# One wait in place of four before the first score row, and hand-overs that wait at the operation itself

## The chip, the cores and the metric
The kernel runs on one core of a Trainium2 chip. The metric is the time on the device in microseconds. One execution of the kernel before was taken by the hardware profiler.

## The reference
The kernel computes a chain of four residual layers on x, 8 sequences of 128 tokens with 512 features, in fp32: x + L0(x) (a quantised weight with a LoRA term), then + L1 (a weight with a LoRA adapter chosen per sequence), then + L2, attention, and last + L3 (a linear layer with a signed term). The change lies in L2 alone. There, for sequence b and group g of 8 (4 query heads and one key head each, head size 128):

- q, k and v are x times Wq, Wk and Wv; q and k are normalised by their root mean square (with a weight) and turned by the rotary angles.
- 512 keys and values come from a paged cache (16 pages of 32 per sequence, given by a block table), and the 128 new ones are put behind them: 640 keys.
- scores = q k^T / sqrt(128), with the cache's keys from the sequence's length onwards masked out; softmax; times the values; and the heads' outputs times Wo are summed into x.

## The kernel before, in words
L0 and L1 come first, and L3 last; between them `attention` does its work as 64 stages (`STEPS`), one for each pair of a group and a sequence. All engines have an instruction list written out by hand: `steps` calls `turn(n, p, outs, ends, works, begins)` of each engine. A turn mixes parts of four stages: it begins stage n + 1 (projections of k, v and q, rotation, transposes), works on stage n (scores and softmax), ends stage n - 1 (transposes of the probabilities, times the values) and adds stage n - 2 into the result. Turns 2 to 61 are two turns in a hardware loop that runs 30 times, in which n is a register's value; the turns before and after are written out, with constants.

fp32 products are made of fp32r parts: each operand is split into a rounded high part (`xH`, `kH`, `qH`, `ptH`, made by ACT as a copy) and the rest (`xL`, `kL`, `qL`, `ptL`, made by DVE in `rest`, line 411), and `passes` (line 61) issues three matmuls for a product. A matmul shows in the trace as a weight load (PEld) and a MATMUL (PE).

The order of PE's work in a turn: score(0), transposes of part 1 of the probabilities, `project_kv` (needs `sums_ok`, DVE's q_sums of the stage just begun, since it writes the same buffer p_q), half of the output projection, score(1), its other half, score(2), transposes of part 2, score(3), `project_q`, then times_values and the other transposes in turn, with the new keys' transpose (line 587) and the queries' transposes (line 596) in between, and last the transposes of part 0 of stage n's probabilities. Behind them stands score(0) of the next turn.

score(0) needs `kH`, `kL`, `qH` and the first 128 columns of `qL`. DVE writes them at the end of a turn in this order: kL of the cache (`cache_lo`), kL of the new keys (`k_lo`), qL of head 0 (`q_lo0`), qL of heads 1 to 3 (`q_lo`), then q_sums (line 497). PE waits for `q_lo0`, `cache_lo`, `k_lo` and, for the scores' buffer, `exp_done` (lines 513 to 520).

SP issues the loads: `load_pages` two stages ahead (waits for `cache_lo` and `v_lo` before it overwrites `k_raw` and `v_raw`), `load_weights` (waits for `w_lo`, which POOL's line 301 sets) and 16 gathers of pages three stages ahead.

Of the kernel before, what the change touches and what calls it, by code (L numbers as in the profile page):

```python
# [13 lines left out]
P = 128  # L14
# [8 lines left out]
CACHE = NPAGE * PAGE  # L23
KT = CACHE // P
KEYS = CACHE + P
# [65 lines left out]
def attention(nc, acc, xTs, qA, qB, kA, kB, ident, key_no, late_from, pages, wH, wL, wr, wall, kv_cache,  # L91
# [8 lines left out]
    with ctx:  # L100
# [6 lines left out]
        def sem(name):  # L107
# [56 lines left out]

        x_lo, q_lo0 = sem("x_lo"), sem("q_lo0")
        row_max_ok, bias_ok, pt_lo, inv_ok = (sem(x) for x in ("row_max_ok", "bias_ok", "pt_lo", "inv_ok"))
        o_lo, q_parts, sums_ok, cache_lo, q_lo, k_lo, added = (sem(x) for x in (
            "o_lo", "q_parts", "sums_ok", "cache_lo", "q_lo", "k_lo", "added"))

# [3 lines left out]
            "k_mean_ok", "k_inv_ok", "q_mean_ok", "q_inv_ok", "k_ready", "q_ready", "const_ok"))  # L173
        act_passed, pool_passed, dve_passed = sem("act_passed"), sem("pool_passed"), sem("dve_passed")

# [28 lines left out]
        def _(sp):  # L204
            copy_pages = page_copier(nc, sp, pages, kv_cache, gathered, pages_copied)

            def load_pages(m, p, slot, times):

                wait(sp, cache_lo, m - 1)
                wait(sp, v_lo, m - 1)  # L210
                sp.wait_ge(pages_copied[slot], 16 * NPAGE * times)
                sp.dma_start(k_raw[p][:, :].rearrange("d (j s) -> d j s", j=NPAGE),
                             gathered[slot, 0, :].rearrange("(j d s) -> d j s", j=NPAGE, d=P)).then_inc(kv_in[p], 16)
                sp.dma_start(v_raw[p][:, :, :],
                             gathered[slot, 1, :].rearrange("(t k d) -> k t d", t=KT, k=P)).then_inc(kv_in[p], 16)
# [27 lines left out]
        def _(pool):  # L243
# [8 lines left out]
            def turn(n, p, outs, ends, works, begins):  # L252
# [11 lines left out]
                if works:  # L264

                    if outs:
                        hold(pool, pool_passed, pv_done, (n - 1) * JT)
                    hold(pool, pool_passed, kv_in[p], 32 * (n // 2 + 1))
                    rounded(vH[p][:, KT, :], kv[p][:, 1, :]).then_inc(v_hi, 1)
                    rounded(vH[p][:, 0:KT, :], v_raw[p][:, :, :]).then_inc(v_hi, 1)  # L270
                    hold(pool, pool_passed, v_hi, (n + 1) * 2)
                    Gp.tensor_tensor(vL[p][:, KT, :], kv[p][:, 1, :], vH[p][:, KT, :].bitcast(FP32), ALU.subtract)
                    Gp.tensor_tensor(vL[p][:, 0:KT, :], v_raw[p][:, :, :], vH[p][:, 0:KT, :].bitcast(FP32),
                                     ALU.subtract).then_inc(v_lo, 1)
                if begins:
# [5 lines left out]
                    Gp.tensor_scalar(k_mean[:, :], k_sum[:, :], 1.0 / P, EPS, ALU.mult, ALU.add).then_inc(k_mean_ok, 1)  # L281
                    hold(pool, pool_passed, k_turned, m)
                    Gp.tensor_tensor(k_u[:, :], kv[q][:, 0, :], a, ALU.mult).then_inc(k_parts, 1)
                    Gp.tensor_tensor(k_w[:, 0:64], kv[q][:, 0, 64:P], b_[:, 0:64], ALU.mult).then_inc(k_parts, 1)
                    Gp.tensor_tensor(k_w[:, 64:P], kv[q][:, 0, 0:64], b_[:, 64:P], ALU.mult).then_inc(k_parts, 1)
                    hold(pool, pool_passed, k_mean_ok, m + 1)
                    Gp.tensor_tensor(k_inv[:, :], k_mean[:, :], halves[:, 0:1], ALU.pow).then_inc(k_inv_ok, 1)
                    hold(pool, pool_passed, k_parts, (m + 1) * 3)
                    Gp.tensor_tensor(k_u[:, :], k_u[:, :], k_w[:, :], ALU.add).then_inc(k_added, 1)
                    hold(pool, pool_passed, k_added, m + 1)  # L290
                    hold(pool, pool_passed, k_inv_ok, m + 1)
                    Gp.tensor_scalar(k_rot[:, :], k_u[:, :], k_inv[:, 0:1], 1.0, ALU.mult, ALU.mult
                                     ).then_inc(k_ready, 1)
                if works:
                    normalise(0)
                    normalise(1)

                    if not isinstance(n, int) or n < STEPS - 2:
                        at = bass.ds(((n + LEAD) % (2 * CHUNKS)) * CHUNK, CHUNK)
                        hold(pool, pool_passed, w_hi, n + 1)  # L300
                        Gp.tensor_tensor(wL[:, at], wr[:, :], wH[:, at].bitcast(FP32), ALU.subtract).then_inc(w_lo, 1)
                    normalise(2)
                if begins:

                    hold(pool, pool_passed, q_parts, m + 1)
                    Gp.tensor_tensor(q_u[:, :, :], q_u[:, :, :], q_w[:, :, :], ALU.add).then_inc(q_ready, 1)  # L306
                if works:
                    normalise(3)
                if begins:

                    hold(pool, pool_passed, sums_ok, m + 1)
                    Gp.tensor_scalar(q_mean[:, :], q_sums[:, :], 1.0, P * EPS, ALU.mult, ALU.add).then_inc(q_mean_ok, 1)  # L312
                    hold(pool, pool_passed, q_mean_ok, m + 1)
                    Gp.tensor_tensor(q_inv[q][:, :], q_mean[:, :], halves[:, :], ALU.pow).then_inc(q_inv_ok, 1)
# [4 lines left out]
        def _(act):  # L319
            A = nc.scalar  # L320
            def place_row(m, parity):

                hold(act, act_passed, q_done, m - 1)
                A.copy(xH[parity][:, :, :], xTs[:, :, bass.ds((m % B) * P, P)]).then_inc(x_hi, 1)

            def turn(n, p, outs, ends, works, begins):
# [34 lines left out]
                if works:  # L362
                    soft(1)
                    if not isinstance(n, int) or n < STEPS - 2:

                        at = bass.ds(((n + LEAD) % (2 * CHUNKS)) * CHUNK, CHUNK)
                        hold(act, act_passed, w_in, 16 * (n + 1))
                        A.copy(wH[:, at], wr[:, :]).then_inc(w_hi, 1)
# [9 lines left out]
                if begins:  # L378

                    hold(act, act_passed, kv_in[q], 32 * (m // 2 + 1))  # L380
                    wait(act, scored, m * R)
# [24 lines left out]
        def _(dve):  # L406
# [11 lines left out]
            def turn(n, p, outs, ends, works, begins):  # L418
# [8 lines left out]
                def masked_max(h):  # L427
# [6 lines left out]
                    if h == 0:  # L434
                        hold(dve, dve_passed, q_inv_ok, n + 1)
                    dve.wait_ge(row_max_ok, n * R + h + 1)
# [7 lines left out]
                if works:  # L444
                    hold(dve, dve_passed, late_ok, n + 1)
                    masked_max(0)
# [40 lines left out]
                if begins:  # L487
                    dve.wait_ge(cache_hi, m + 1)
                    rest(kL[:, 0:CACHE], k_raw[q][:, :], kH[:, 0:CACHE]).then_inc(cache_lo, 1)
                    dve.wait_ge(k_hi, m + 1)  # L490
                    rest(kL[:, CACHE:KEYS], scores[0][:, 0, 0:P], kH[:, CACHE:KEYS]).then_inc(k_lo, 1)
                    dve.wait_ge(q_hi, m + 1)
                    rest(qL[:, 0:P], turned[1][:, 0:P], qH[:, 0:P]).then_inc(q_lo0, 1)
                    rest(qL[:, P:R * P], turned[1][:, P:R * P], qH[:, P:R * P]).then_inc(q_lo, 1)
# [12 lines left out]
        def _(pe):  # L507
            def turn(n, p, outs, ends, works, begins):
# [3 lines left out]
                def score(h):  # L512
                    if h == 0:
                        pe.wait_ge(q_lo0, n + 1)
                        pe.wait_ge(cache_lo, n + 1)
                        pe.wait_ge(k_lo, n + 1)
                    if h == 1:
                        pe.wait_ge(q_lo, n + 1)
                    if not (isinstance(n, int) and n == 0 and h < 2):
                        pe.wait_ge(exp_done, n * R + h - 1)  # L520
# [966 lines left out]
```

## Time and profile before

| | us |
|---|---|
| median of 3 runs (lowest to highest) | 1277.98 (1277.66 to 1278.45) |
| the profiled execution | 1279.31 |
| its span, first to last instruction | 1277.5 |
| PE busy | 1207.7 (95%) |
| PEld (weight loads) busy | 1042.3 (82%) |
| DVE busy | 995.8 (78%) |
| POOL busy | 853.6 (67%) |
| ACT busy | 792.7 (62%) |

The engines' columns are busy shares of the whole span. Instructions of a sequencer (waits, registers, DMA issues) do not count as busy and appear with a q behind the engine's name. "Idle before" is the time that an engine stood still ahead of an instruction, with what released it; "issue" stands for time in which the profile shows nothing waited for.

### The profile page before, as it was taken

How to read it: one execution, taken by the hardware profiler on the slowest of the kernel's cores; microseconds unless marked ns; L12 is line 12 of the kernel's file. 1: busy time of each engine (PE TensorE's matmuls, PEld its weight loads, DVE VectorE, ACT ScalarE, POOL GpSimd, SP SyncE). 2: the span in 40 equal slices, each digit the busy share in tenths (PEclk: the TensorE clock that was granted, in tenths of full speed). 3: DMA queues.
4: the chain of work that ended last, by engine and by line, in shares of the span. 5: the costliest groups of instructions: out<-in, count | busy, mean ns of one | idle time of the engine just before them, and what ended most of it. 6: DMA issues, size and time to landing. Idle time of an engine off the chain costs nothing. (4 is left out here: it accounts for less than half of the span.)

```text
span 1277.5 us, 30606 instructions
## 1 busy us (share of the span) xinstructions
PE 1207.7 (95%) x6872; PEld 1042.3 (82%) x6872; DVE 995.8 (78%) x2191; ACT 792.7 (62%) x1633; POOL 853.6 (67%) x1266
## 2 busy tenths in 40 slices
PE   2488799999999999999999999999999999999988
PEld 0476688888888888888888888888888888888767
DVE  6873688888888888888888888888888888888633
ACT  3534566666666666666666666666666766666544
POOL 4413777777777777777777777777777777777511
PEclk9989899999999999999999999999999999999999
DMA  4122233333323333333332333333332333332045
GB/s 172 47 70 60 59 84 84 84 84 84 83 73 78 80 85 83 84 83 84 84 76 70 84 84 84 83 84 84 84 77 70 83 83 84 84 85 54 1 146 192
DMA packets 234854, 106.60 MB, mean 83 GB/s; under 512 B 152657, under 2 KB 218450, under 8 KB 234706
## 3 DMA queue, kind: packets, MB, share of 16 engines
q1 hardware_dynamic: 233680, 106.20, 31.9%
q10 hardware_dynamic: 1154, 0.18, 0.1%
q8 instruction: 8, 0.13, 0.0%
q14 instruction: 12, 0.10, 0.0%
HBM read 104.20 MB, written 35.65 MB: 109 GB/s over the span
## 5 line engine op out<-in xcount | busy, mean ns | idle before, releaser
L342 ACT ACTIVATE prob<-scores,bias,q_inv 128x640 f32<-128x640 f32 x256 | 226.9, 886 | 298.7 <-DVE bias L437 298.7
L411 DVE TENSOR_TENSOR ptL<-turned,ptH 128x512 fp32r<-128x512 f32 x320 | 220.7, 690 | 104.4 <-ACT ptH L335 101.5
L431 DVE CUSTOM_DVE_ANT_0 scores<-scores,late 128x640 f32<-128x640 f32 x256 | 211.8, 827 | 45.6 <-PE scores L61 36.8
L259 POOL TENSOR_SCALAR prob<-prob,den_inv 128x640 f32<-128x640 f32 x256 | 205.7, 804 | 19.4 <-DVE den_inv L442 19.4
L335 ACT CAST ptH<-turned 128x512 fp32r<-128x512 f32 x320 | 179.2, 582 | 25.6 <-PE turned L537 25.6
L537 PE MATMUL turned<-ident,prob 128*128 128x128 f32 x1280 | 193.0, 274 | 0.1
L537 PEld LDWEIGHTS turned<-ident,prob 128*128 128x128 f32 x1280 | 161.0, 142 | 27.6 <-POOL prob L259 0.5
L61 PE MATMUL p_q<-wH,xH 128*128 (+1 forms) x512 | 179.2, 350 | 2.8 <-DVE xL L411 2.3
L61 PE MATMUL p_q<-wH,xL 128*128 (+1 forms) x512 | 173.8, 339 | 0.0
L61 PE MATMUL scores<-kH,qH 128*128 128x320 f32 x512 | 170.4, 333 | 3.5 <-ACT prob L342 2.5
L61 PE MATMUL p_q<-wL,xH 128*128 (+1 forms) x512 | 173.2, 338 | 0.0
L61 PE MATMUL scores<-kL,qH 128*128 128x320 f32 x512 | 158.8, 310 | 0.0
L61 PE MATMUL scores<-kH,qL 128*128 128x320 f32 x512 | 158.4, 309 | 0.0
L61 PE MATMUL p_o<-ptH,vH 128*128 128x512 f32 x320 | 148.0, 463 | 2.4 <-DVE ptL L411 1.9
L61 PE MATMUL p_o<-ptL,vH 128*128 128x512 f32 x320 | 127.2, 397 | 0.0
L61 PE MATMUL p_o<-ptH,vL 128*128 128x512 f32 x320 | 127.0, 397 | 0.0
L306 POOL TENSOR_TENSOR q_u<-q_u,q_w 128x512 f32<-128x512 f32 x64 | 83.2, 1299 | 55.7 <-DVE q_u L480 55.7
L61 PEld LDWEIGHTS scores<-kH,qH 128*128 128x128 f32 x512 | 96.8, 189 | 21.3 <-issue 10.8
L312 POOL TENSOR_SCALAR q_mean<-q_sums 128x4 f32<-128x4 f32 x64 | 12.4, 193 | 146.1 <-DVE q_sums L497 146.1
L61 PEld LDWEIGHTS p_q<-wH,xH 128*128 128x128 f32 x512 | 98.0, 191 | 11.6 <-DVE xL L411 2.5
L61 PEld LDWEIGHTS p_q<-wL,xH 128*128 128x128 f32 x512 | 97.8, 191 | 10.6
L61 PEld LDWEIGHTS p_q<-wH,xL 128*128 128x128 f32 x512 | 98.1, 192 | 7.9
(211 smaller groups left out, 2919.4 us busy)
## 6 DMA issues: line engine op xcount, KB each, us to landing
gathered<-in_kv_cache SPq DMA_DIRECT2D x1024, 32.0 KB, 2.1
wr<-in_wall SPq DMA_DIRECT2D x64, 320.0 KB, 3.3
k_raw<-gathered SPq DMA_DIRECT2D x64, 256.0 KB, 3.5
v_raw<-gathered SPq DMA_DIRECT2D x64, 256.0 KB, 4.0
raw_mask<-in_mask SPq DMA_DIRECT2D x8, 1024.0 KB, 5.5
xTs<-in_xT SPq DMA_DIRECT2D x2, 1024.0 KB, 11.4
out<-y SPq DMA_DIRECT2D x8, 256.0 KB, 2.1
r_raw<-in_wall SPq DMA_DIRECT2D x5, 320.0 KB, 3.8
```

The costliest lines, as they stand in the source:

```text
L61: return nc.tensor.matmul(o, l, r, start=start, stop=stop)
L259: done = Gp.tensor_scalar(prob[p][:, h, :], prob[p][:, h, :], den_inv[p][:, h:h + 1], 1.0, ALU.mult, ALU.mult)
L306: Gp.tensor_tensor(q_u[:, :, :], q_u[:, :, :], q_w[:, :, :], ALU.add).then_inc(q_ready, 1)
L312: Gp.tensor_scalar(q_mean[:, :], q_sums[:, :], 1.0, P * EPS, ALU.mult, ALU.add).then_inc(q_mean_ok, 1)
L335: A.copy(ptH[j % 3][:, :], turned[BANK[j]][:, :]).then_inc(pt_hi, 1)
L342: A.activation(prob[p][:, h, :].rearrange("p (a k) -> p a k", a=2), scores[h % 2][:, :, 0:HALF], ACT.Exp, bias=bias[p][:, h:h + 1], scale= ...
L411: return V.tensor_tensor(o, full, high.bitcast(FP32), ALU.subtract)
L431: V.tensor_tensor_reduce(out=s, in0=s, in1=late[:, :, :], scale=1.0, scalar=LOWEST, op0=ALU.subtract, op1=ALU.max, accum_out=row_max[:, h: ...
L537: last = nc.tensor.transpose(turned[BANK[j]][:, h * P:(h + 1) * P], prob[buffer][:, h, j * P:(j + 1) * P], ident[:, :])
```

## The change
Three things are edited, all in `attention`. The semaphores `cache_lo`, `k_lo` and `q_lo0` become one, `row_lo`, incremented three times a stage; score(0) waits for 3 (n + 1) of it, and no longer for `exp_done`. SP's load waits for 3 (m - 1) of it. And 14 calls of `hold` become `wait` or `wait_ge`.

```diff
-        x_lo, q_lo0 = sem("x_lo"), sem("q_lo0")
+        x_lo, row_lo = sem("x_lo"), sem("row_lo")
...
             def load_pages(m, p, slot, times):
-                wait(sp, cache_lo, m - 1)
+                wait(sp, row_lo, 3 * (m - 1))
...
(POOL)
-                        hold(pool, pool_passed, pv_done, (n - 1) * JT)
+                        wait(pool, pv_done, (n - 1) * JT)
...
-                    hold(pool, pool_passed, v_hi, (n + 1) * 2)
+                    wait(pool, v_hi, (n + 1) * 2)
...
-                    hold(pool, pool_passed, k_turned, m)
+                    wait(pool, k_turned, m)
...
-                    hold(pool, pool_passed, k_mean_ok, m + 1)
+                    wait(pool, k_mean_ok, m + 1)
...
-                    hold(pool, pool_passed, k_parts, (m + 1) * 3)
+                    wait(pool, k_parts, (m + 1) * 3)
...
-                    hold(pool, pool_passed, k_added, m + 1)
+                    wait(pool, k_added, m + 1)
                     hold(pool, pool_passed, k_inv_ok, m + 1)
...
-                        hold(pool, pool_passed, w_hi, n + 1)
+                        wait(pool, w_hi, n + 1)
...
-                    hold(pool, pool_passed, q_parts, m + 1)
+                    wait(pool, q_parts, m + 1)
...
-                    hold(pool, pool_passed, q_mean_ok, m + 1)
+                    wait(pool, q_mean_ok, m + 1)
...
(ACT)
-                hold(act, act_passed, q_done, m - 1)
+                wait(act, q_done, m - 1)
...
-                        hold(act, act_passed, w_in, 16 * (n + 1))
+                        act.wait_ge(w_in, 16 * (n + 1))
...
-                    hold(act, act_passed, kv_in[q], 32 * (m // 2 + 1))
+                    act.wait_ge(kv_in[q], 32 * (m // 2 + 1))
...
(DVE)
-                        hold(dve, dve_passed, q_inv_ok, n + 1)
+                        dve.wait_ge(q_inv_ok, n + 1)
...
-                    hold(dve, dve_passed, late_ok, n + 1)
+                    dve.wait_ge(late_ok, n + 1)
...
-                    rest(kL[:, 0:CACHE], k_raw[q][:, :], kH[:, 0:CACHE]).then_inc(cache_lo, 1)
+                    rest(kL[:, 0:CACHE], k_raw[q][:, :], kH[:, 0:CACHE]).then_inc(row_lo, 1)
                     dve.wait_ge(k_hi, m + 1)
-                    rest(kL[:, CACHE:KEYS], scores[0][:, 0, 0:P], kH[:, CACHE:KEYS]).then_inc(k_lo, 1)
+                    rest(kL[:, CACHE:KEYS], scores[0][:, 0, 0:P], kH[:, CACHE:KEYS]).then_inc(row_lo, 1)
                     dve.wait_ge(q_hi, m + 1)
-                    rest(qL[:, 0:P], turned[1][:, 0:P], qH[:, 0:P]).then_inc(q_lo0, 1)
+                    rest(qL[:, 0:P], turned[1][:, 0:P], qH[:, 0:P]).then_inc(row_lo, 1)
...
(PE)
                 def score(h):
                     if h == 0:
-                        pe.wait_ge(q_lo0, n + 1)
-                        pe.wait_ge(cache_lo, n + 1)
-                        pe.wait_ge(k_lo, n + 1)
+                        pe.wait_ge(row_lo, 3 * (n + 1))
                     if h == 1:
                         pe.wait_ge(q_lo, n + 1)
-                    if not (isinstance(n, int) and n == 0 and h < 2):
+                    if h >= 2 or h == 1 and not (isinstance(n, int) and n == 0):
                         pe.wait_ge(exp_done, n * R + h - 1)
```

## Rows read from the trace of the kernel before

**Rows 1.** Table by stretches, the loop: us, busy us (instructions) of five engines, clock, DMA
```profile
165.70:1163.50 997.80, 997.80 (x5903) 872.99 (x5902) 827.35 (x1889) 661.03 (x1417) 738.28 (x1121) 1.00 0.33 81
```

**Rows 2.** List of waits, 165 to 1171 us: who <- releaser: us, times, longest
```profile
ACT prob L342 <- DVE bias L437: 274.2, 238, 1.9
...
PEld scores L61 <- issue: 10.8, 60, 0.2
```

**Rows 3.** Instructions by time, DVE and PEld: start us, us, what
```profile
589.08 0.19 PEld L61 LDWEIGHTS scores<-kH,qH 128*128 128x128 f32 x1 [0.17 <-issue]
...
605.55 0.29 DVE L411 TENSOR_TENSOR qL<-turned,qH 128x128 fp32r<-128x128 f32 x1
...
605.98 0.19 PEld L61 LDWEIGHTS scores<-kH,qH 128*128 128x128 f32 x1 [0.17 <-issue]
```

**Rows 4.** Line 520 (ns min/median/max, starts): the loop; what runs 605.92 to 605.93
```profile
L520 PEldq FUSED_REGOPS  x60: 42/42/48, 166.0 to 1163.8; - x60
...
L520 PEldq FUSED_REGOPS  x1: 42/42/42, 605.9 to 605.9; - x1
```

**Rows 5.** Instructions by time, the second turn behind the loop, DVE and PEld
```profile
1197.48 0.76 DVE L411 TENSOR_TENSOR qL<-turned,qH 128x128 fp32r<-128x128 f32 x2 [0.17 <-ACT qH L386]
...
1197.82 0.19 PEld L61 LDWEIGHTS scores<-kH,qH 128*128 128x128 f32 x1
```

**Rows 6.** By time, DVE and PEld; sequencer lines 57 (606.94-606.95) and 61 (607.19-607.20)
```profile
606.23 0.68 DVE L497 TENSOR_REDUCE q_sums<-p_q 128x4 f32<-128x512 f32 x1
...
L57 PEldq EVENT_SEMAPHORE  x1: 51/51/51, 606.9 to 606.9; - x1
...
L61 PEldq FUSED_REGOPS  x1: 148/148/148, 607.0 to 607.0; - x1
...
607.29 0.19 PEld L61 LDWEIGHTS p_q<-wH,xH 128*128 128x128 f32 x1
```

**Rows 7.** The same of an early turn; the sequencer's line 61 in 235.25 to 235.26
```profile
234.12 0.68 DVE L497 TENSOR_REDUCE q_sums<-p_q 128x4 f32<-128x512 f32 x1
...
L61 PEldq FUSED_REGOPS  x1: 148/148/148, 235.1 to 235.1; - x1
...
235.31 0.19 PEld L61 LDWEIGHTS p_q<-wH,xH 128*128 128x128 f32 x1
```

**Rows 8.** Line 186 (`hold`) in the loop; list of waits, the loop
```profile
L186 POOLq EVENT_SEMAPHORE  x1002: 17/17/17, 167.6 to 1164.8; - x167
...
POOL vL L272 <- POOL vH L250: 11.0, 60, 0.2
```

**Rows 9.** Instructions by time, ACT and PEld
```profile
591.94 0.89 ACT L342 ACTIVATE prob<-scores,bias,q_inv 128x640 f32<-128x640 f32 x1 [1.08 <-DVE bias L437]
...
595.35 0.19 PEld L61 LDWEIGHTS scores<-kH,qH 128*128 128x128 f32 x1
```

**Rows 10.** Instructions by time, POOL, PE and PEld, ahead of the queries' transposes
```profile
602.74 1.30 POOL L306 TENSOR_TENSOR q_u<-q_u,q_w 128x512 f32<-128x512 f32 x1 [0.83 <-DVE q_u L480]
...
604.06 0.40 PE L61 MATMUL p_o<-ptL,vH 128*128 128x512 f32 x1
...
604.10 0.14 PEld L596 LDWEIGHTS turned<-ident,q_u 128*128 128x128 f32 x1
...
604.30 0.60 PE L596 MATMUL turned<-ident,q_u 128*128 128x128 f32 x4
```

**Rows 11.** SP's waits in the loop; DMA issues (KB, us to landing); instructions by time
```profile
SPq L57 <- POOL wL L301: 3.1, 12, 0.4
...
wr<-in_wall SPq DMA_DIRECT2D x64, 320.0 KB, 3.3
...
601.37 0.36 SPq L221 DMA_DIRECT2D wr<-in_wall  x1
...
610.18 1.29 POOL L273 TENSOR_TENSOR vL<-v_raw,vH 128x512 fp32r<-128x512 f32 x1
...
613.48 0.71 ACT L368 CAST wH<-wr 128x640 f32 x1
```

More of the change, by code:

```diff
@@ L163, in attention @@
         x_hi = sem("x_hi")
-        x_lo, q_lo0 = sem("x_lo"), sem("q_lo0")
+        x_lo, row_lo = sem("x_lo"), sem("row_lo")
         row_max_ok, bias_ok, pt_lo, inv_ok = (sem(x) for x in ("row_max_ok", "bias_ok", "pt_lo", "inv_ok"))
-        o_lo, q_parts, sums_ok, cache_lo, q_lo, k_lo, added = (sem(x) for x in (
-            "o_lo", "q_parts", "sums_ok", "cache_lo", "q_lo", "k_lo", "added"))
+        o_lo, q_parts, sums_ok, q_lo, added = (sem(x) for x in (
+            "o_lo", "q_parts", "sums_ok", "q_lo", "added"))
         v_hi, v_lo, w_lo, normed, k_parts, k_added = (sem(x) for x in (
@@ L173, in attention @@
             "k_mean_ok", "k_inv_ok", "q_mean_ok", "q_inv_ok", "k_ready", "q_ready", "const_ok"))
-        act_passed, pool_passed, dve_passed = sem("act_passed"), sem("pool_passed"), sem("dve_passed")
+        pool_passed, dve_passed = sem("pool_passed"), sem("dve_passed")
         w_in = sem("w_in")
```

## The prediction
> **What bounds the kernel now.** I read the page's busy shares first, then the table by stretches, the list of waits, and last the order of instructions in single turns. The attention loop takes 998 of the 1277.5 us, and there TensorE is at its upper clock level (granted 1.00, which is 2.4 GHz) with matmuls issued in every microsecond, while DVE, POOL and ACT have idle time [rows 1]. The reader must not stop at "PE busy 997.80 of 997.80 us": the ends of matmuls are modelled and overlap, so a short stall does not show in that column. It shows in the weight loads. In the list of waits of the loop, PE and PEld have one entry, 10.8 us over 60 turns before the scores' weight load, put down to "issue", some 0.18 us a turn. The largest entry, 274.2 us, is ACT waiting for DVE's bias, as engines do that are not the bottleneck [rows 2]. So 60 turns of 16.90 us (weight load at 589.08, next at 605.98 [rows 3]) are bound by PE, and PE stalls in one place: ahead of score(0).
>
> What ends that stall? In the turn at 605 us the first part of qL is written at 605.55 for 0.29 us, so it is done at 605.84; the weight load starts at 605.98, 0.14 us later (0.13 by the unrounded stamps) [rows 3]. 
>
> **The change, part by part.**
> (1) score(0). The product 3(n+1) needs nothing that arrives late, so it is formed ahead, and the one wait sits on the matmul itself. The tiles' slices are fixed, so nothing else is emitted between. The trace of before shows this form: in the two turns behind the loop thresholds are constants, no register instruction exists, and q_lo0 is waited for at the matmul. In the second of them the first qL part (0.29 us as in [rows 3]) ends at 1197.48 + 0.29 = 1197.77 and the load starts at 1197.82: 0.05 us in place of 0.13 [rows 5]. Gain at this place: 0.08 us a turn (0.078 unrounded). The rest of the stall, 0.18 - 0.08 = 0.10 us, stays: it is the chain queries' transposes, ACT's qH, DVE's qL.
>
> The row has 0.08 us for three waits fewer. The Trainium skill, Advanced Engine Details and Errata, section Network/Comms, has 50 to 100 ns for a sequencer's reading of one semaphore; three in a row would be 0.15 to 0.30 us a turn, 9 to 18 us in all, as an estimate. The row decides against it: two of the three are over before q_lo0 comes.
>
> (2) What is late next. After score(0) PE runs four transposes and then project_kv, which waits for sums_ok. That wait is a sequencer instruction (51 ns) followed by a register instruction of 148 ns, and only then the weight load. DVE's q_sums ends at 606.23 + 0.68 = 606.91; the wait instruction is already there at 606.94, the register instruction is over by 607.20; the load starts at 607.29 [rows 6]. From a register instruction's end to the load it feeds takes 0.05 us, as in the score (over before 605.93, load at 605.98) and at 235.26, load at 235.31 [rows 3, 4, 7]. So the earliest start is 607.20 + 0.05 = 607.25, and 607.29 has a reserve of 0.04 us. q_sums hangs on the queries' transposes, through ACT and DVE, and not on score(0), so it does not move. PE comes 0.08 us early, waits 0.04 us for the sequencer, and 0.04 us is left per turn.
>
> (3) The holds. Each hold is a wait instruction with an increment that blocks its sequencer; POOL has 1002 of them in the loop, 17 a turn, of 17 ns each [rows 8]. Per turn the change turns 9 of POOL's 17, 2 of DVE's 6 and ACT's 3 (counted in the code) into waits at the operation or merges them with a neighbour. POOL gains most: a hold costs 0.18 us from release to start (11.0 us over 60, vL behind vH at line 272 [rows 8]), while a wait at the operation costs PE 0.05 us [rows 5]. POOL's own price for such a wait stands in no row of the loop; between 0 and 0.18 us saved I take 0.13, the difference of these two, each. None of it is on PE's path: DVE's late_ok and q_inv_ok lead to bias and exp of head 0, and ACT has 1.08 us idle before that exp, but the exp starts at 591.94 and PE asks for its result only at score(2), 595.35, which PE's own work brings on [rows 9]. POOL's q_u ends at 604.05 and PE's load for the query transposes starts at 604.10, tight, yet the first transpose starts only at 604.30, 0.20 us after its load, since a 512-column matmul went in at 604.06 in front of it [rows 10]. The earlier POOL start only widens this. If that cover were gone, a hold would be worth up to 0.18 us a turn. So I cost the holds at nothing.
>
> The Trainium skill, VectorE: DVE Perf Modes, section "The DRAIN you can't avoid", reports eight copies that take the same time with a semaphore after each as with one after the last; by it the dropped increments are worth nothing and the sum stays. Its eight copies have no holds, and the rows of this case price one on POOL at 0.18 us from release to start, so the page's nothing is met here only because PE's work covers it.
>
> (4) SP. load_pages now waits for all three writes of the row instead of kL's first, but it waits for v_lo as well, which comes later (vL is written until 610.18 + 1.29 = 611.47, the row's three parts of that turn by 605.84); nothing [rows 3, 11]. It gets one product more per turn, taken at 0.01 to 0.05 us (PE's register instruction of two results takes 42 ns [rows 4], and here the product can join an existing one). SP is nearly full: in the loop it waits 3.1 us in all for wL, 0.05 us a turn, so its natural pace is about 16.85 us, just under PE's future 16.86 [rows 11]. This looks dangerous and is not: the weights it issues at 601.37 land after 3.3 us and ACT casts them at 613.48, 8.8 us of reserve, and falling behind by 0.05 us a turn over 60 turns uses 3.0 us of it.
>
> **The sum.** 60 turns x 0.08 = 4.8 us gross, less 60 x 0.04 = 2.4 us given back at project_kv, less nothing elsewhere: 2.4 us; by unrounded stamps 2.5. The unrolled turns gain nothing, being in the new form already. The profiled execution took 1279.31 us (span 1277.5 and 1.8 around it); 1279.3 - 2.5 = 1276.8. The median of the runs shown, 1277.98, is 1.3 lower, and carries over: 1275.5 us.
>
> **Rivals.**
> A, the full 0.08 us stays, 60 x 0.078 = 4.7 us: 1273.3. It needs the path from sums_ok to the load to be shorter than I think, or q_sums to move forward. For it: the reserve comes from stamps 0.01 us apart. Against: the wait instruction follows q_sums' end by 0.03 us, so the sequencer already stands there, and each later step has its own row [rows 6].
> B, nothing: 1277.3 to 1278.4. Either the wait is again taken by a sequencer instruction (the change does not do what it says), or another engine's chain sets 16.90 us. For it: SP's pace, and POOL's q_u 0.05 us ahead of PE. Against: [rows 5] and the only PE entry in the waits.
> C, slower: the hand-over from the wait instruction to the 148 ns register instruction at project_kv. In the turn at 234.8 us it came late: q_sums ended at 234.80, the register instruction at 235.26, the load at 235.31, 0.51 us after q_sums instead of 0.38 [rows 7]. The changed instruction list shifts every address behind it; if this late hand-over came in each turn, PE would start p_q 0.51 - 0.38 = 0.13 us later than now: 0.13 x 60 = 7.8 us slower, 1285.8. It decides from a path over 0.38 us. Against: the turn at 606 us shows nothing of it, and the loop's list of waits has no entry of p_q [rows 2, 6].
> D, larger gain, 5 to 8 us: a hold on a cross-engine chain that I took as covered. Against: PE has no other idle entry in the loop.
>
> **Chances and range.** Forecast (1.9 to 3.0 us gained) 0.54, A 0.16, B 0.16, C 0.09, D 0.05. Two tenths of a per cent, what a measurement of this kernel can tell from no change, is 2.6 us, right at the forecast's upper half, so that case splits: 0.27 of it counts as faster. Faster 0.27 + 0.16 + 0.05 = 0.48; within 0.27 + 0.16 = 0.43; slower 0.09. The range runs from A with a little more, 1273.0, to B's end, 1278.4.
>
> **What would show it.** Right: the load of score(0) some 0.05 us after the first qL part; no entries of lines 516 and 520 ahead of it on PE's sequencer; turns of 16.86 us; a p_q load 0.34 us after q_sums instead of 0.38, with the transposes before it ending early; POOL's gaps before q_inv and vL down from 0.18 us. Wrong: turns of 16.83 us (A), of 16.90 (B) or above (C: p_q load 0.5 us after q_sums). If q_sums itself ends earlier or later against the query transposes, step 2 is wrong. If POOL's or ACT's gaps shrink and a turn shortens by more than 0.08 us, the holds were not free.

## The result, and the profile after

The changed kernel takes 1294.68 us (median of 4 runs, 1292.13 to 1295.18), the kernel before 1278.22 us in the same session (4 runs, 1277.66 to 1278.75): a ratio of 1.0126, 95% interval 1.0111 to 1.0141. It is 16.5 us slower. The forecast was 1275.5 us and the range ended at 1278.4. The profiled execution of after took 1295.01 us, with a span of 1293.2 us.

First the table by stretches. Columns as in [rows 1]; of before I take the same stretch, 165 to 1190 us, anew. Before:

```profile
165.00:1190.00 1025.00, 1025.00 (x6067) 897.17 (x6066) 848.82 (x1939) 678.13 (x1454) 757.89 (x1154) 1.00 0.32 80
```

After:

```profile
165.00:1190.00 1025.00, 1018.46 (x5967) 881.23 (x5967) 837.37 (x1906) 665.33 (x1433) 774.12 (x1136) 1.00 0.33 80
```

The clock is the same (1.00, 2.4 GHz). In the same 1025 us PE does 100 matmuls less, 1.7%, and for the first time has real idle time, 6.5 us. All engines do less work, but POOL is busy for 16 us more: some of its instructions have become longer. The list of waits of after says where PE stands (165 to 1190 us; who <- releaser: us, times, longest):

```profile
ACT prob L342 <- DVE bias L437: 293.5, 239, 1.9
...
PEld p_o L61 <- DVE ptL L411: 20.6, 39, 0.6
...
POOL k_rot L292 <- POOL k_u L289: 14.2, 60, 0.2
...
PEld turned L535 <- issue: 9.4, 39, 0.3
```

The entry of [rows 2], PEld ahead of the scores, is gone, as forecast. In its place stands a larger one: 39 times PE waits some 0.53 us for DVE's ptL (the low part of the transposed probabilities) ahead of a p_o load (times the values). The loop of after runs past 1190 us, and over all its 60 turns it is 40 turns that are hit and 20 that are not. The entry of line 535 belongs to the same turns and is not to be added to it. Two turns of after side by side show the whole chain. Instructions by time (start us, us, what), first a hit turn (score(0)'s load at 629.65 to 646.99: 17.34 us), then a clean one (646.99 to 663.87: 16.88 us):

```profile
629.65 0.19 PEld L61 LDWEIGHTS scores<-kH,qH 128*128 128x128 f32 x1
...
638.25 0.80 POOL L259 TENSOR_SCALAR prob<-prob,den_inv 128x640 f32<-128x640 f32 x1
638.35 0.71 DVE L437 SCALAR_TENSOR_TENSOR bias<-row_max,q_inv 128x1 f32<-128x1 f32 x1
639.09 0.89 ACT L342 ACTIVATE prob<-scores,bias,q_inv 128x640 f32<-128x640 f32 x1 [1.23 <-DVE bias L437]
643.84 1.29 DVE L411 TENSOR_TENSOR ptL<-turned,ptH 128x512 fp32r<-128x512 f32 x2
643.88 0.14 PEld L585 LDWEIGHTS scores<-ident,k_rot 128*128 128x128 f32 x1
644.59 0.19 PEld L61 LDWEIGHTS p_o<-ptH,vH 128*128 128x128 f32 x1 [0.57 <-DVE ptL L411]
645.03 1.31 POOL L259 TENSOR_SCALAR prob<-prob,den_inv 128x640 f32<-128x640 f32 x1
645.05 0.71 DVE L411 TENSOR_TENSOR kL<-k_raw,kH 128x512 fp32r<-128x512 f32 x1
...
646.99 0.19 PEld L61 LDWEIGHTS scores<-kH,qH 128*128 128x128 f32 x1
647.32 0.68 DVE L497 TENSOR_REDUCE q_sums<-p_q 128x4 f32<-128x512 f32 x1
648.35 0.19 PEld L61 LDWEIGHTS p_q<-wH,xH 128*128 128x128 f32 x1
...
655.65 0.81 POOL L259 TENSOR_SCALAR prob<-prob,den_inv 128x640 f32<-128x640 f32 x1
655.70 0.16 DVE L437 SCALAR_TENSOR_TENSOR bias<-row_max,q_inv 128x1 f32<-128x1 f32 x1
655.90 0.89 ACT L342 ACTIVATE prob<-scores,bias,q_inv 128x640 f32<-128x640 f32 x1 [0.68 <-DVE bias L437]
660.65 0.69 DVE L411 TENSOR_TENSOR ptL<-turned,ptH 128x512 fp32r<-128x512 f32 x1
661.24 0.14 PEld L585 LDWEIGHTS scores<-ident,k_rot 128*128 128x128 f32 x1
661.48 0.19 PEld L61 LDWEIGHTS p_o<-ptH,vH 128*128 128x128 f32 x1
...
663.53 0.76 DVE L411 TENSOR_TENSOR qL<-turned,qH 128x128 fp32r<-128x128 f32 x2
663.87 0.19 PEld L61 LDWEIGHTS scores<-kH,qH 128*128 128x128 f32 x1
```

The bias of head 2, which ACT needs for its exp, is a DVE instruction on 128 numbers, 0.16 us long. In the hit turn it takes 0.71 us. It ends at 638.35 + 0.71 = 639.06, and POOL's prob of head 0 (normalise(0), line 259), which had started 0.10 us ahead of it, ends at 638.25 + 0.80 = 639.05: DVE stands still until POOL's instruction is over. In the clean turn prob starts only 0.05 us ahead, and nothing happens. From there the delay runs on: exp of head 2 starts 639.09 - 629.65 = 9.44 us into the turn in place of 655.90 - 646.99 = 8.91, DVE's ptL of part 3 of the keys 14.19 in place of 13.66, and behind the new keys' transpose (line 585) PE's p_o load starts 0.71 us after the transpose's load in place of 0.24. That is 0.47 us, and the turn is 0.46 us longer.

In nanoseconds, over the 55 turns in the middle of the loop: in after the bias takes 670 to 743 ns in 37 turns, in which prob starts 63 to 139 ns ahead of it, and 160 ns in 18 turns, in which it starts 39 to 56 ns ahead. The hit turns have a median of 17.36 us, the clean ones 16.86. In before prob starts between 44 ns ahead and 96 ns behind, the bias takes 158 to 200 ns, and a turn 16.90 us. The sum nearly closes: 40 hits x 0.50 = 20.0 us lost, 60 x 0.045 = 2.7 us gained, 17.3 us slower against 16.5 measured.

The trace of before shows both halves of this, and the prediction uses neither. By time again, before: the middle of a turn, the place ahead of the p_o load, and one turn just behind the loop:

```profile
602.71 0.69 DVE L411 TENSOR_TENSOR ptL<-turned,ptH 128x512 fp32r<-128x512 f32 x1
603.25 0.14 PEld L587 LDWEIGHTS scores<-ident,k_rot 128*128 128x128 f32 x1
603.49 0.19 PEld L61 LDWEIGHTS p_o<-ptH,vH 128*128 128x128 f32 x1
...
631.54 0.81 POOL L259 TENSOR_SCALAR prob<-prob,den_inv 128x640 f32<-128x640 f32 x1
631.54 0.18 DVE L437 SCALAR_TENSOR_TENSOR bias<-row_max,q_inv 128x1 f32<-128x1 f32 x1
...
1189.09 0.80 POOL L259 TENSOR_SCALAR prob<-prob,den_inv 128x640 f32<-128x640 f32 x1
1189.19 0.70 DVE L437 SCALAR_TENSOR_TENSOR bias<-row_max,q_inv 128x1 f32<-128x1 f32 x1
```

The last pair is the collision itself, with 0.10 us between the starts and both ends at 1189.89. The middle pair shows how near the turns of the loop were to it. And the first rows give the reserve behind it: ptL ends at 603.40, its load starts at 603.49, and with 0.05 us from a result to the load that waits for it [rows 5], 0.04 us is all that this place can take.

The lock works in the other direction too. DVE's kL of the cache also reads two operands in the chip's on-chip memory (SBUF). Durations (ns min/median/max), before:

```profile
L411 DVE TENSOR_TENSOR kL<-k_raw,kH x61: 683/1156/1194, 164.4 to 1179.0; 128x512 fp32r<-128x512 f32 x61
...
L259 POOL TENSOR_SCALAR prob<-prob,den_inv x241: 789/802/820, 175.2 to 1189.1; 128x640 f32<-128x640 f32 x121
```

and after:

```profile
L411 DVE TENSOR_TENSOR kL<-k_raw,kH x59: 681/719/1110, 180.2 to 1177.4; 128x512 fp32r<-128x512 f32 x59
...
L259 POOL TENSOR_SCALAR prob<-prob,den_inv x238: 797/808/1325, 174.1 to 1189.4; 128x640 f32<-128x640 f32 x119
```

In before kL starts during POOL's prob of head 3 and waits it out: 1156 ns for a job of 683. In the hit turns of after POOL's prob comes later, the two start within 0.08 us of each other (645.03 and 645.05 above), kL takes about 0.71 us, and it is POOL's prob that is held, up to 1325 ns. No wait of PE is put down to it. These 0.5 us in each hit turn are where POOL's added busy time comes from.

The Trainium skill, SBUF — State Buffer, section "SBUF: two separate sides", states the rule: GpSimd and a VectorE instruction with two SBUF inputs (this one only against a GpSimd instruction that reads SBUF) or in a 2-port mode use one port pair under an exclusive lock, and whichever starts first has it for its whole instruction. The trace agrees with the lock and with its length (both ends within 0.01 us). The stamps of the starts alone do not tell who wins: a prob that starts 39 to 56 ns ahead does not hold the bias of head 2, one that starts 63 ns ahead does. This margin is that pair's and no general one. In 20 of the hit turns of after the bias of head 1 is held too, to 332 ns or a little more, by a k_w of POOL that leads by 3 to 10 ns:

```profile
223.09 0.32 POOL L284 TENSOR_TENSOR k_w<-kv,kB 128x64 f32<-128x64 f32 x1
223.10 0.33 DVE L437 SCALAR_TENSOR_TENSOR bias<-row_max,q_inv 128x1 f32<-128x1 f32 x1
```

Hit turns with such a bias of head 1 are no longer than those without (means of 17.33 and 17.38 us in the middle of the loop). A held instruction costs something only where what it feeds has no reserve.

### The profile page after: what moved, and what is told of

Read it like the earlier page. It is cut to its first block and busy times, and to the rows that moved or that the text cites. A ratio compares the mean times of both kernels' runs of the same rounds, so it can differ in the third digit from the quotient of the medians.

```text
span 1293.2 us, 29759 instructions
## 1 busy us (share of the span) xinstructions
PE 1215.4 (94%) x6872; PEld 1038.2 (80%) x6872; DVE 996.4 (77%) x2191; ACT 789.4 (61%) x1633; POOL 882.2 (68%) x1266
## 5 line engine op out<-in xcount | busy, mean ns | idle before, releaser
L411 DVE TENSOR_TENSOR ptL<-turned,ptH 128x512 fp32r<-128x512 f32 x320 | 216.7, 689 | 95.0 <-ACT ptH L335 92.0
L259 POOL TENSOR_SCALAR prob<-prob,den_inv 128x640 f32<-128x640 f32 x256 | 226.6, 886 | 46.9 <-DVE den_inv L442 46.9
L335 ACT CAST ptH<-turned 128x512 fp32r<-128x512 f32 x320 | 175.6, 584 | 12.0 <-PE turned L535 12.0
L535 PEld LDWEIGHTS turned<-ident,prob 128*128 128x128 f32 x1280 | 156.7, 141 | 31.8 <-issue 9.6
L61 PE MATMUL p_o<-wH,oH 128*128 (+1 forms) x256 | 101.1, 395 | 2.0 <-DVE oL L411 1.9
```

Source lines behind the costliest of these rows:

```text
L61: return nc.tensor.matmul(o, l, r, start=start, stop=stop)
L259: done = Gp.tensor_scalar(prob[p][:, h, :], prob[p][:, h, :], den_inv[p][:, h:h + 1], 1.0, ALU.mult, ALU.mult)
L335: A.copy(ptH[j % 3][:, :], turned[BANK[j]][:, :]).then_inc(pt_hi, 1)
L411: return V.tensor_tensor(o, full, high.bitcast(FP32), ALU.subtract)
L535: last = nc.tensor.transpose(turned[BANK[j]][:, h * P:(h + 1) * P], prob[buffer][:, h, j * P:(j + 1) * P], ident[:, :])
```

## The experiments

Theory: the removed holds on POOL bring k_rot and prob of head 0 forward, in front of the bias of head 2, and the bias is held for the rest of prob. Rivals: the merged semaphore of the score row costs something of its own; the delay comes from ACT's or DVE's hand-overs; or what holds DVE is something other than its two operands in SBUF. Medians of before in the three sessions: 1277.52, 1277.99 and 1278.13 us. A turn is measured from one score(0) load to the next; numbers in nanoseconds are from the traces' unrounded stamps. Leads and durations are those of the 55 turns in the middle of the loop. The turn just behind the loop, whose bias of head 2 is hit in before (1189.19 us above), is hit in the kernels that keep all of POOL's holds too.

**The row alone** (all holds kept).

```diff
-                        pe.wait_ge(q_lo0, n + 1)
-                        pe.wait_ge(cache_lo, n + 1)
-                        pe.wait_ge(k_lo, n + 1)
+                        pe.wait_ge(row_lo, 3 * (n + 1))
```

> The row_lo edit alone; all fourteen holds stay as before. Theory P (the loss is DVE's bias of head 2 standing behind POOL's prob of head 0, which the removed holds brought too early): without the hold edits prob starts no earlier against that bias than before, so no bias over 0.25 us, every loop turn about 16.86 us (the forecast's 0.08 us gained at score(0), 0.04 given back at project_kv), 1275.5 us. Rival R (the loss comes with row_lo itself, by the earlier score(0) or by SP's product): turns of 17.35 us appear here too, 1285 us or more.

Measured: 1276.01 us (11 runs, 1275.16 to 1278.25), ratio 0.9989 (0.9979 to 0.9998). Prob of head 0 starts 15 to 135 ns behind the bias in every turn, no bias of head 2 is above 204 ns, and turns are 16.87 us, 0.035 us shorter. The score's load comes 53 ns after the first qL part (131 in before), the p_q load 344 ns after q_sums (382). This is the prediction's steps 1 and 2 without step 3, and at these two places it is what they said. The time falls by 1.5 us (0.3 to 2.7 by the interval), where 2.4 was forecast. Part of the difference stands at the loop's end. SP has no wait for wL left in this kernel, and the time from the weights' landing to their cast shrinks from 8.0 us in the turn at 190 us to 0.2 us; from 1068 us on ACT waits for the transfer. The list of waits, and the last of these casts by time:

```profile
ACT wH L368 <- DMA wr<-in_wall: 4.1, 6, 1.3
...
1169.86 0.73 ACT L368 CAST wH<-wr 128x640 f32 x1 [1.26 <-DMA wr<-in_wall]
```

In this turn PE's p_o load stands for 0.78 us, and the turn takes 17.55 us, against 16.82 in before. The bias of head 1 is held in every second turn (220 to 255 ns) and costs nothing that shows.

**The holds alone** (the four waits of the row kept).

```diff
-                    hold(pool, pool_passed, k_added, m + 1)
+                    wait(pool, k_added, m + 1)
...
```

> The fourteen hold edits alone; score(0) and the three semaphores as before. Theory P: POOL's prob of head 0 comes 0.07 to 0.1 us earlier against DVE's bias of head 2, and without the 0.04 us that row_lo's shorter turn puts the bias forward, more turns than 2 in 3 are hit: biases of 0.7 us in nearly all turns, turns near 17.4 us, 1300 to 1307 us, slower than the whole change. Rival R: no long bias, 1278 us.

Measured: 1305.09 us (4 runs), ratio 1.0216 (1.02 to 1.0231). This is worse than the whole change. A pair by time:

```profile
641.74 0.80 POOL L259 TENSOR_SCALAR prob<-prob,den_inv 128x640 f32<-128x640 f32 x1
641.91 0.63 DVE L437 SCALAR_TENSOR_TENSOR bias<-row_max,q_inv 128x1 f32<-128x1 f32 x1
```

and the waits, 165 to 1190 us:

```profile
PEld p_o L61 <- DVE ptL L411: 26.4, 58, 0.5
PEld turned L537 <- issue: 14.6, 58, 0.3
```

Every turn of the loop but the first is hit; prob leads by 166 to 233 ns. The mean turn is 17.36 us, 0.45 more than before, and 60 x 0.45 = 27 us is the whole loss. The stamps also show why the whole change is milder: prob's lead is 166 to 233 ns here and 39 to 139 ns with the row edit added, since that edit brings PE's scores, and the bias behind them, forward in the turn. So the semaphore of the row is no part of the harm.

**The whole change with one hold put back**, that of k_added, right ahead of k_rot and prob.

```diff
-                    wait(pool, k_added, m + 1)
+                    hold(pool, pool_passed, k_added, m + 1)
```

> The whole change, with the one hold before POOL's k_rot (k_added) put back. Theory P: k_rot starts about 0.07 us later, prob of head 0 right behind it too, so it starts less than 0.06 us before the bias in nearly all turns: long biases gone or in few turns, 1275 to 1280 us. If instead the whole POOL chain being earlier, or DVE's and ACT's holds, do it, most turns stay at 17.35 us and the time stays above 1288 us.

Measured: 1288.06 us (4 runs), ratio 1.0078 (1.0062 to 1.0093). Two turns in a row, by time:

```profile
635.49 0.80 POOL L259 TENSOR_SCALAR prob<-prob,den_inv 128x640 f32<-128x640 f32 x1
635.57 0.73 DVE L437 SCALAR_TENSOR_TENSOR bias<-row_max,q_inv 128x1 f32<-128x1 f32 x1
...
652.95 0.81 POOL L259 TENSOR_SCALAR prob<-prob,den_inv 128x640 f32<-128x640 f32 x1
652.95 0.20 DVE L437 SCALAR_TENSOR_TENSOR bias<-row_max,q_inv 128x1 f32<-128x1 f32 x1
```

Every second turn is hit (27 of 55; lead 75 to 89 ns, 17.37 us) and the others are clean (16.87 us). I had expected nearly all of it back: one hold moves prob by 0.07 us, and that was enough for half of the turns only. The time is the one that I had named for the other case (above 1288 us), in which the whole POOL chain or the other engines' holds bring prob forward; its other sign, most turns long, did not come. So the hold of k_added is one part of the shift and not all of it, and the last experiments show where the rest lies. That every hit has a lead of 75 ns or more and every clean turn one of 31 ns or less agrees with the leads in after.

**The bias with one operand in SBUF**, q_inv as the instruction's per-partition scalar; all else as in the changed kernel.

```diff
-                    V.scalar_tensor_tensor(bias[p][:, h:h + 1], row_max[:, h:h + 1], -1.0, q_inv[p][:, h:h + 1],
-                                           ALU.mult, ALU.mult).then_inc(bias_ok, 1)
+                    V.tensor_scalar(bias[p][:, h:h + 1], row_max[:, h:h + 1], q_inv[p][:, h:h + 1], -1.0,
+                                    ALU.mult, ALU.mult).then_inc(bias_ok, 1)
```

> The whole change, with the bias written as a tensor_scalar: row_max its only tensor input, q_inv a scalar pointer, in place of a scalar_tensor_tensor with two tensor inputs. Theory P with the cause that the two inputs in SBUF share a way with POOL: the bias no longer waits for POOL's prob whatever their order, all biases near 0.16 us, turns of 16.86 us or less, 1275 us. Rival Q (DVE is held by POOL's prob for another reason, whatever the form of the DVE instruction): biases of 0.7 us stay in 2 turns of 3 and the time stays at 1292 to 1295 us.

Measured: 1279.28 us (10 runs), ratio 1.0014 (1.0004 to 1.0023). A pair by time, and the durations of the 243 biases from 165 to 1190 us (ns min/median/max):

```profile
697.84 0.81 POOL L259 TENSOR_SCALAR prob<-prob,den_inv 128x640 f32<-128x640 f32 x1
697.93 0.21 DVE L437 TENSOR_SCALAR bias<-row_max,q_inv 128x1 f32<-128x1 f32 x1
```

```profile
L437 DVE TENSOR_SCALAR bias<-row_max,q_inv x243: 212/214/216, 167.4 to 1188.2; 128x1 f32<-128x1 f32 x122
```

In half of the turns of the loop POOL leads by 74 to 100 ns, as in hit turns of after, and the bias takes its 214 ns. Nothing of the order of the work was changed, and of the 16.5 us 1.8 are left, each taken against before in its own session. This is the experiment that settles what holds DVE: the second tensor operand in SBUF, against a POOL instruction under way. The expected 1275 us and biases of 0.16 us were missed. Turns are 16.91 us, 0.04 more than with the row alone; that this is the form's own price, 214 ns in place of 160 where only 0.04 us can be spared, is likely and was not tested.

**POOL made to wait for the bias.**

```diff
                 def normalise(h):
+                    if h == 0:
+                        pool.wait_ge(bias_ok, n * R + 3)
```

> The whole change, and POOL waits for bias_ok of head 2 ahead of prob of head 0, so that this prob can never start before that bias. Theory P (the loss is only the order of these two instructions): no bias of head 2 over 0.25 us, turns of about 16.87 us, the time of the row_lo edit alone, 1275 to 1277 us, although POOL starts prob of head 0 some 0.3 us later than in the whole change. Rival R2 (the removed holds also cost elsewhere, or POOL's chain is needed early): turns stay above 16.95 us, 1281 us or more.

Measured: 1280.24 us (11 runs), ratio 1.0021 (1.0012 to 1.003). Prob of head 0 now starts 446 ns behind the bias and no bias of head 2 is hit, but the expected 1275 to 1277 us were missed, and the turns stand at the edge of what I had named for harm elsewhere (above 16.95 us). By time:

```profile
633.24 1.57 POOL L303 TENSOR_TENSOR wL<-wr,wH 128x640 f32 x1
634.52 0.31 DVE L439 SCALAR_TENSOR_TENSOR bias<-row_max,q_inv 128x1 f32<-128x1 f32 x1
```

POOL's wL, delayed with prob, is still at work when the bias of head 3 comes, and this bias ends with it (634.81 and 634.83). It lasts 0.15 us longer in each turn, and turns are 16.95 us, 0.08 more than with the row alone. The same lock at a new place. PE's wait ahead of p_o is back in half of the turns (165 to 1190 us):

```profile
PEld p_o L61 <- DVE ptL L413: 5.2, 31, 0.2
```

No run takes the delay at head 3 away, so that all of the 0.08 us comes from it is argued and not shown.

**The same wait with the holds alone.**

> The fourteen hold edits with the same guard, score(0) and its semaphores as before. Theory P: the 27 us that the hold edits cost alone vanish; turns of 16.90 us, 1277 to 1279 us: the holds themselves are worth nothing. Rival R2: above 1283 us. If the holds' 0.1 to 0.2 us each were of use: below 1275 us.

Measured: 1283.14 us (4 runs), ratio 1.0043 (1.0028 to 1.0058); turns of 16.99 us, biases of head 3 of 307 to 332 ns. Expected were 1277 to 1279 us, and the time is at the edge of what I had named for harm elsewhere (above 1283). Against the holds alone, 22 of 27 us are back. So the collision at the bias of head 2 is most of the harm of the holds there as well. The 5 us or so that are left agree with the bias of head 3, held as in the run before, and no run shows its share apart.

**The row alone, and q's sums awaited alone.** The second term of the prediction, the 0.04 us given back at project_kv, hangs on a register instruction of 148 ns, which stands behind the waits for x_lo and w_lo. Those two move ahead of the transposes before it.

```diff
-                    pe.wait_ge(x_lo, m + 1)
-                    wait(pe, w_lo, n)
+                    if not ends:
+                        pe.wait_ge(x_lo, m + 1)
+                        wait(pe, w_lo, n)
...
                 if works:
                     score(0)
+                if ends and begins:
+                    pe.wait_ge(x_lo, m + 1)
+                    wait(pe, w_lo, n)
```

> The row_lo edit alone, and PE waits for x_lo and w_lo ahead of the transposes in front of project_kv, so that sums_ok is the only wait there and sits on the register instruction itself: the 51 ns wait instruction and its 55 ns hand-over leave the path. Theory G (what score(0) gained is half given back at that path): p_q's load follows q_sums by 0.24 us at the earliest, does not wait, and the full 0.08 us stays: turns of 16.83 us, 1273.5 us, 2.3 us under the row_lo edit alone. Rival: another path binds first, turns stay at 16.87 us and the time at 1276 us.

Measured: 1274.31 us (11 runs, 1273.11 to 1275.58), ratio 0.9974 (0.9965 to 0.9983), turns of 16.85 us. By time:

```profile
603.10 0.68 DVE L497 TENSOR_REDUCE q_sums<-p_q 128x4 f32<-128x512 f32 x1
...
603.61 0.51 PEld L535 LDWEIGHTS turned<-ident,prob 128*128 128x128 f32 x4
604.08 0.19 PEld L61 LDWEIGHTS p_q<-wH,xH 128*128 128x128 f32 x1
```

The p_q load follows the transposes' loads without a gap, 0.30 us after q_sums. Step 2 was right that this place takes gain away, and with it out of the way the gain of the row becomes 3.7 us (against the median of before of that session, 1277.99). Turns of 16.83 us and 1273.5 us were expected; what holds the last 0.02 us a turn stays open. The weights land 6 to 7 us ahead of their cast to the end in this kernel, and its last turn of the loop is no longer than the others. This kernel is faster than both.

**The whole change with both additions**, the wait on POOL and the moved waits on PE.

> The whole change with the guard on POOL and the moved waits of project_kv together. Theories P and G: no long bias and turns of 16.83 us, 1273 to 1274 us, faster than both kernels of the case. If POOL's later prob of head 0 matters once PE's turn is shorter, turns of 16.87 us and 1276 us.

Measured: 1278.58 us (11 runs), ratio 1.0006 (0.9997 to 1.0015), turns of 16.91 us, biases of head 3 of 303 to 322 ns. The moved waits give 1.7 us here, but the expected 1273 to 1274 us were missed by far: the collision at head 3 stays, and PE waits for ptL ahead of p_o 60 times (10.0 us in all).

**The whole change with POOL's nine holds put back**, so that ACT's and DVE's five waits alone are in the new form.

```diff
-                    wait(pool, k_added, m + 1)
+                    hold(pool, pool_passed, k_added, m + 1)
...
```

> The whole change with POOL's nine holds put back, so that only ACT's three and DVE's two waits stand at the operation itself. Theory (it is the hand-overs on POOL alone that move prob of head 0 in front of the bias of head 2): prob of head 0 starts 10 to 135 ns after that bias as in the kernel with the row edit alone, no bias of head 2 above 250 ns, turns of 16.87 us, 1276 us in all; ACT's and DVE's holds are worth nothing. Rival (an earlier ACT or DVE also brings POOL's operands forward, by way of late_ok or the copy of new keys): long biases of 670 to 740 ns in some turns, about 0.48 us for each, 1280 to 1290 us.

Measured: 1275.86 us (10 runs, 1275.12 to 1277.28), ratio 0.9983 (0.9974 to 0.9992). Prob starts 16 to 119 ns behind the bias, no bias of head 2 is above 203 ns, turns are 16.87 us: the kernel with the row alone over again. One bias is held even so, that of head 0, to 242 to 257 ns in every turn, by a vH of POOL that leads by 47 to 61 ns; the turns are no longer for it. The list of waits shows the hand-over on POOL back at its old size, as in before:

```profile
POOL k_rot L292 <- POOL k_u L289: 18.4, 60, 0.3
```

It is 14.2 us in after. So the harm comes from taking POOL's holds away, and ACT's and DVE's are worth nothing that can be measured, in either direction.

**The same with q's sums awaited alone.**

> The same kernel with the waits for x_lo and w_lo of project_kv moved ahead of the probabilities' transposes, so that the wait for q's sums is alone in front of the q projection's register instruction. Theory (this gain and the score row's are independent of ACT's and DVE's holds): 1274.3 us as the row edit with the same move, turns of 16.85 us, q projection's load no longer waiting behind the sums. Rival (ACT's and DVE's holds carry a gain of their own once nothing blocks the bias): 1272 to 1273.5 us. If POOL's wL or prob lands on a bias anew, 1277 or more, with biases above 300 ns to be seen at head 1 or 3.

Measured: 1275.37 us (7 runs, 1274.58 to 1275.88), ratio 0.9973 (0.9962 to 0.9984), turns of 16.85 us, biases of head 2 at 159 to 170 ns. Beside 0.9974 for the row with the same move, it is the same result; ACT's and DVE's holds show no gain here either. The median is 1.1 us above the expected 1274.3: here too the weights come late at the end, as with the row alone, and the last turn of the loop takes 17.51 us. The fastest forms found keep POOL's holds.

## Why the prediction was wrong

Steps 1 and 2 held at their places, to the hundredth of a microsecond. **Step 1**: from the start of the pair of qL parts to the score's load it is 663.53 to 663.87, 0.34 us, against 605.55 to 605.98, 0.43, in [rows 3]. **Step 2**: p_q's load starts 0.35 us after q_sums (647.32 + 0.68 = 648.00, load at 648.35), where 0.34 was forecast, and moving the waits away releases part of the rest. The clean turns of after last 16.86 us, the forecast's own number. **Step 4** was not put to the test by the changed kernel, whose turns are longer. Where turns are 16.87 us, with the row alone, it was too small: it let SP fall behind by 0.05 us a turn and use 3.0 of 8.8 us of reserve, and the whole reserve was used up, some 0.15 us a turn, which cost 0.7 us in the loop's last turn. Its "nothing" was right to within 1 us.

**Step 3 failed**: "None of it is on PE's path", "The earlier POOL start only widens this", "So I cost the holds at nothing". It followed each removed hold along the semaphores, asked who waits for the result, found room everywhere [rows 9, 10], and concluded that an earlier start can do no harm. Its sizes were not far off: a hand-over on POOL gains 0.07 us at k_rot (a gap of 0.31 us becomes 0.24) and 0.10 at vL, against the 0.13 taken. What it left out is that POOL and DVE exclude each other in some instructions without any semaphore. For an instruction that holds another engine for its whole length, an earlier start can move a collision onto the path. Here a move of some 0.1 to 0.2 us put a 0.80 us POOL instruction in front of a 0.16 us one on the chain to PE, and that chain had 0.04 us to spare.

Of the **rivals**, A and D had the wrong sign, and B no change at all. C was the slower case, but at a place that did not move (p_q's load comes 0.34 to 0.35 us after q_sums in the loop of after); its 7.8 us were half of what came. D named the holds as not covered and thought only of a gain from it. The range was built on these places and could not hold a time 16.5 us above before, since no case priced a longer instruction. The list of what would show it names shrinking POOL gaps and a turn shortened by more than 0.08 us; the gaps shrank, and the turn became longer.

What stays open: why two of three turns are hit in after and every second one in the kernel with one hold put back. The lead alternates between turns already in before (5 ns ahead to 11 behind, then 71 to 87 behind, in the six turns from 632 us on). It goes with the two turns that make up the loop's body: in after all 30 second turns of the body are hit and 10 of the 30 first ones, in the kernel with one hold put back all 30 second turns and no first one. What makes the two turns of the body differ, the runs do not show.

## What to carry to other kernels

Before an edit that makes POOL earlier (or later) by even 0.1 us, list which DVE instructions with two SBUF operands start within a microsecond of POOL's long ones, and what each of them feeds; look in the durations' maxima, not the medians, for instructions that were held already. A short DVE instruction on the path to the bound engine can be given one tensor operand in SBUF, or a fixed distance to POOL's work. Both had a price here (1279.28 and 1280.24 us), and to leave POOL's holds in place was better (1275.86). And a wait removed from an engine that is not the bound is to be costed by what its earlier work will run into, not at zero.

## What the runs showed of the hardware

Not expected: a DVE instruction on 128 numbers, 160 ns alone, takes up to 743 ns when an 802 ns POOL instruction has started 63 ns or more ahead, and 160 ns when the start is 39 to 56 ns ahead; for the bias of head 1 behind POOL's k_w a lead of 3 to 10 ns is enough (332 ns). With one tensor operand in SBUF and the other given as per-partition scalar, the bias is not held at any lead seen in the loop (up to 100 ns), at 214 ns of its own. Where kL goes first, DVE's kL runs at 0.71 us and POOL's prob of 0.80 us takes up to 1.33. On PE's sequencer a wait that falls on a register instruction costs 131 ns from the result to the load, the same wait at the matmul 53 ns.
